# Weights of the first expert pairs broadcast by TensorE, sigmoid and softmax from Silu, and part of the recurrent stage done ahead

**Trace summary.** The page is one execution under the profiler, slowest core; times in us unless marked ns, Lnnn a source line. Parts: engine busy times, 40 slices in busy tenths (PEclk is TensorE's granted clock), DMA queues, the critical chain, the costliest instruction groups (busy, mean ns, idle before and its releaser), DMA issues. The chain is left out here.

```text
span 593.0 us, 7605 instructions; the slowest of 8 cores (581.3 to 593.0 us)
## 1 busy us (share of the span) xinstructions
PE 501.6 (85%) x2392; PEld 342.7 (58%) x2392; DVE 404.0 (68%) x975; ACT 297.7 (50%) x509; POOL 283.7 (48%) x259
## 2 busy tenths in 40 slices
PE   7899899997877999999559855869497988897895
PEld 4698577885646777865224212344275856656673
DVE  5437767874345658743598899999958856766383
ACT  2622567665503576657655863448336545323252
POOL 3231156565361456654289768889305652100133
PEclk9859999999889899999859996898798999999898
DMA  7660242440010423420143232320012410000040
GB/s 161 140 175 19 67 149 79 124 143 18 2 36 3 146 91 115 131 94 1 30 116 108 88 93 55 90 85 37 2 48 60 116 27 1 1 1 1 1 105 22
DMA packets 36316, 41.25 MB, mean 70 GB/s; under 512 B 14303, under 2 KB 21724, under 8 KB 36276
## 3 DMA queue, kind: packets, MB, share of 16 engines
q1 hardware_dynamic: 36276, 40.77, 25.0%
HBM read 40.05 MB, written 0.70 MB: 69 GB/s over the span
## 5 line engine op out<-in xcount | busy, mean ns | idle before, releaser
L941 POOL TENSOR_TENSOR mlp_hl<-mlp_h,mlp_hh 128x512 fp32r<-128x512 f32 x95 | 122.3, 1290 | 112.3 <-ACT mlp_hh L884 112.2
L884 ACT ACTIVATE mlp_hh<-mlp_h 128x512 fp32r<-128x512 f32 x95 | 59.8, 630 | 61.4 <-PE bank L969 35.7
L1908 POOL TENSOR_TENSOR ssm_dbu<-ssm_du,ssm_bs 128x512 f32<-128x512 f32 x64 | 80.6, 1288 | 14.2 <-DVE ssm_st L1846 6.9
L948 PE MATMUL bank<-minus_half,identb 128*128 128x256 bf16 x574 | 83.8, 289 | 3.0 <-POOLq L409 2.3
L967 PE MATMUL bank<-mlp_xh,f_hi 128*128 128x512 f32 x182 | 76.2, 419 | 5.4 <-ACTq L2687 2.7
L2119 PE MATMUL bank<-ssm_sc,ident 128*128 128x512 f32 x128 | 66.9, 654 | 13.8 <-POOL ssm_sc L1918 12.0
L805 DVE SCALAR_TENSOR_TENSOR bank<-bank,bu_sb,mlp_sil 128x512 f32<-128x512 f32 x64 | 48.4, 756 | 39.1 <-ACT mlp_sil L896 38.9
L969 PE MATMUL bank<-mlp_xh,f_lo 128*128 128x512 f32 x182 | 72.7, 399 | 0.0
L968 PE MATMUL bank<-mlp_xl,f_hi 128*128 128x512 f32 x182 | 72.5, 398 | 0.0
L948 PEld LDWEIGHTS bank<-minus_half,identb 128*128 128x128 bf16 x574 | 58.5, 108 | 18.4 <-issue 6.1
L817 DVE TENSOR_TENSOR mlp_h<-bank,mlp_wb 128x512 f32<-128x512 f32 x88 | 60.9, 692 | 11.1 <-issue 5.0
(11 more groups left out here) (458 smaller groups left out, 882.9 us busy)
## 6 DMA issues: line engine op xcount, KB each, us to landing
mlp_wb<-mlp_rows SPq DMA_DIRECT2D x128, 128.0 KB, 3.0
ssm_bs<-ssm_rows SPq DMA_DIRECT2D x16, 512.0 KB, 3.7
mlp_wb<-mlp_rows SPq DMA_DIRECT2D x20, 256.0 KB, 4.2
ssm_cs<-ssm_rows SPq DMA_DIRECT2D x7, 256.0 KB, 4.4
st<-in_L_ffn_w SPq DMA_DIRECT2D x3, 512.0 KB, 5.4
st<-in_L_ffn_Wg SPq DMA_DIRECT2D x2, 512.0 KB, 7.3
st<-in_L_ffn_Wu SPq DMA_DIRECT2D x2, 512.0 KB, 9.3
st<-in_L_ffn_Wd SPq DMA_DIRECT2D x2, 512.0 KB, 8.4
```

Of the source, the lines that this page charges most:

```text
L884: nc.scalar.activation(D["hh"][:, b, :], D["h"][:, b, :], ACT.Copy).then_inc(m_hh, 1)
L941: nc.gpsimd.tensor_tensor(D["hl"][:, b, :], D["h"][:, b, :], D["hh"][:, b, :].bitcast(FP32), ALU.subtract).then_inc(m_hl, 1)
L948: nc.tensor.matmul(bank[:, 0:2 * P], identb[:, :], minus_half[:, :].bitcast(BF16), start=True, stop=True)
L1908: G.tensor_tensor(D["dbu"][:, u % DBU_RING, :], D["du"][c % 2][:, blk, :], D["bs"][:, g % 2, n % GROUP, :], ALU.mult).then_inc(s_dbu, 1)
```

**Timings so far.**

- time, median of 3 runs (lowest to highest): 598.49 us (595.68 to 599.95)
- profiled execution: 594.81 us; span of the slowest core 593.0 us
- busy: TensorE, VectorE, ScalarE, GpSimd: 501.6, 404.0, 297.7, 283.7 us
- TensorE busy, 100 to 145 us (inside the first ffn0): 43.32 of 45.00 us
- TensorE busy and granted clock, 148.3 to 165 us (rnn's first part): 14.98 of 16.70 us, 0.90
- the same, 165 to 191 us (rest of rnn, opening of ffn0): 20.07 of 26.00 us, 0.93
- span of the fastest core: 581.3 us

**Task.**

```python
x = x + linear_attention(_layernorm(x))              # "lin"
x = x + L0_ffn(_layernorm(x))                        # "ffn0": 32 experts of 64, top 8, and a shared one
x = x + recurrent(_layernorm(x))                     # "rnn": h = h @ A.T + x @ B.T, y = h @ C.T
x = x + L0_ffn(_layernorm(x))
x = x + state_space(_layernorm(x))                   # "ssm"
x = x + L1_ffn(_layernorm(x))                        # "ffn1": 8 experts of 128, top 2, and a shared one
x = x + mlstm(_layernorm(x))
x = x + L1_ffn(_layernorm(x))

# L0_ffn
aff = jax.nn.sigmoid(jnp.dot(x, Wr) + br)
top_v, top_i = jax.lax.top_k(aff, 8)
top_w = top_v / (jnp.sum(top_v, axis=-1, keepdims=True) + 1e-09)
down = einsum(silu(x @ Wg[e] + bg[e]) * (x @ Wu[e] + bu[e]), Wd[e]) + bd[e]
routed = jnp.einsum('te,eth->th', w_full, down)      # w_full: top_w at top_i, else 0

# L1_ffn
scores = jax.nn.softmax(xt @ gate_w.T, axis=1)       # top 2 scale the expert's input

# recurrent: A, B and C are divided by sigma, from ten power iterations (square roots of sums)
```

**Modification.** For 32 experts, sigmoid(x) is now Silu(x)/x: VectorE replaces values near zero and forms the reciprocal, ScalarE runs Silu, VectorE multiplies. For 8 experts the softmax's exponentials, s(x)/s(-x) for the sigmoid s, become Silu(x)/Silu(-x), after a clamp away from zero; the sign cancels in the normalization. The two first pairs of ffn0 get their weights by TensorE, from a copy in which each expert's column is repeated 64 times; the DMAs of these rows go. The square roots and their two table loads move to slot 12 of the first ffn0. The norm, the transposes and the projection of rnn's first half move into slots 19 to 26 of the first ffn0; the second half's statistics move to its end.

```diff
@@ class Mlp
-                self.steps = 5 if kind == 0 else 10
+                self.steps = 10 if kind == 0 else 11
-                self.casts = 2 if kind else 0
+                self.casts = 2
-                    dve = [{0: -5, 4: 7, 5: 8}, {0: 12, 4: 25, 5: 26}]
+                    dve = [{0: -5, 3: 5, 4: 7, 5: 8}, {0: 12, 3: 23, 4: 25, 5: 26}]
-                    act = [{1: -3, 2: 3, 3: 5, 7: 10}, {1: 14, 2: 21, 3: 23, 7: 28}]
+                    act = [{1: -3, 2: 3, 3: 6, 7: 10}, {1: 14, 2: 21, 3: 24, 7: 28}]
+        RNN_AHEAD = {
+            "vector": {19: ("stats",), 21: ("xn0",), 22: ("xn1",)},
+            "gpsimd": {19: ("pow",)},
+            "scalar": {24: ("xT",), 26: ("u",)},
+            "tensor": {24: ("turn",), 26: ("bx",)}}
@@ mlp_order
             finish(m.sups - 1, m.sups - 1, 0)
-            if m.ahead:
+            if m.ahead and not m.beside:
                 for what in SSM_AHEAD_LAST.get(lane, ()):
                     m.ahead(m, what)
             finish(m.sups - 1, m.sups - 1, 1)
             if m.ahead and lane == "vector":
                 m.ahead(m, "stats", 1)
@@ mlp_vector
+                    if m.kind == 0 and st == 3:
+                        e.wait_ge(m_logits, t + 1)
+                        x = m.misc(j)[:, 0:SUP * E0].rearrange("p (k e) -> p k e", k=SUP)
+                        step(nc.vector.tensor_scalar(D["rep"][:, :, :], x, -NEAR_ZERO, None, ALU.is_ge))
+                        step(nc.vector.scalar_tensor_tensor(D["rep"][:, :, :], x, NEAR_ZERO, D["rep"][:, :, :], ALU.is_lt, ALU.mult))
+                        step(nc.vector.scalar_tensor_tensor(D["w"][:, :, :], D["rep"][:, :, :], 2 * NEAR_ZERO, x, ALU.mult, ALU.add))
+                        step(nc.vector.reciprocal(D["rep"][:, :, :], D["w"][:, :, :]))
+                    elif m.kind == 0 and st == 4:
                         e.wait_ge(m_aff, t + 1)
-                        aff = m.misc(j)[:, 0:SUP * E0].rearrange("p (k e) -> p k e", k=SUP)
+                        aff = D["w"][:, :, :]
+                        step(nc.vector.tensor_tensor(aff, D["rest"][:, :, :], D["rep"][:, :, :], ALU.mult))
@@ mlp_vector, 8 experts, stage 4
+                        step(nc.vector.tensor_scalar(D["rep"][:, :, 0:E1], D["rep"][:, :, 0:E1], -NEAR_ZERO, None, ALU.min))
@@ mlp_vector, start of the block
-                nc.vector.memset(D["h"][E0:I0, 2, :], 0.0).then_inc(m_zeros, 1)
+                e.wait_ge(m_w, m.sup0 + 1)
+                for q in range(m.casts):
+                    nc.vector.tensor_copy(D["gs"][:, q, :].rearrange("p (k a i) -> p k a i", k=SUP, a=2),
+                                          D["rest"][:, :, 2 * q:2 * q + 2, None].to_broadcast([P, SUP, 2, I0])).then_inc(m_spread, 1)
+                nc.vector.memset(D["h"][E0:I0, 2, :], 0.0).then_inc(m_spread, 1)
@@ mlp_scalar
-                    e.wait_ge(m_logits, t + 1)
-                    aff = m.misc(j)[:, 0:SUP * E0]
-                    nc.scalar.activation(aff, aff, ACT.Sigmoid).then_inc(m_aff, 1)
+                    e.wait_ge(m_top, j * m.steps + (m.step0 + 3))
+                    nc.scalar.activation(D["rest"][:, :, :], D["w"][:, :, :], ACT.Silu).then_inc(m_aff, 1)
-                    nc.scalar.activation(D["w"][:, :, 0:E1], D["rep"][:, :, 0:E1], ACT.Sigmoid)
-                    nc.scalar.activation(D["rest"][:, :, 0:E1], D["rep"][:, :, 0:E1], ACT.Sigmoid, scale=-1.0).then_inc(m_exp, 1)
+                    nc.scalar.activation(D["w"][:, :, 0:E1], D["rep"][:, :, 0:E1], ACT.Silu)
+                    nc.scalar.activation(D["rest"][:, :, 0:E1], D["rep"][:, :, 0:E1], ACT.Silu, scale=-1.0).then_inc(m_exp, 1)
@@ mlp_scalar, behind each slot's Silu
+                if m.kind == 0 and j == 0 and q < m.casts:
+                    cast_copy(q)
+            def cast_copy(q):
+                e.wait_ge(m_cast, m.cast0 + q + 1)
+                nc.scalar.activation(D["wb"][:, q, :], CAST[q][:, :], ACT.Copy).then_inc(m_row[q], m.per_row)
-            mlp_order(m, "scalar", prep, parts, nothing, (), finish)
+            mlp_order(m, "scalar", prep, parts, nothing, (), finish, lambda q: power_roots(e) if q == ROOTS_AT else None)
@@ mlp_tensor, wide
                 three(GB[b][:, :], 0, q, D["xh"][par][:, :], D["xl"][par][:, :], True, True).then_inc(m_gate, 1)
-                if j == 0 and 0 < q < 3:
-                    keep_busy(banks[5], 4)
+                if j == 0 and q < m.casts:
+                    cast(q)
+                if j == 0 and q == 2:
+                    keep_busy(MISC, 4)
@@ power_roots
+            nc.scalar.preload_act_table(ACT.Sqrt)
             e.wait_ge(p_gain, 1)
             nc.scalar.activation(rnn["norm"][:, :, :], rnn["sums"][:, :, :], ACT.Sqrt).then_inc(p_norm, 1)
+            nc.scalar.preload_act_table(ACT.Silu)
@@ lin_vector
-            opening(4, 5)
+            opening(3, 4, 5)
@@ lin_scalar
+            S.preload_act_table(ACT.Silu)
             for k in range(3):
                 hi_scalar(e, 1, k)
                 if k < 2:
                     opening(2 + k)
-            S.preload_act_table(ACT.Sqrt)
-            power_roots(e)
-            S.preload_act_table(ACT.Silu)
             opening(7)
@@ rnn_vector, rnn_scalar, rnn_tensor: the first half is taken ahead
-            rnn_turns((1, 0), stage)
+            prep("xn", 1)
-            powers_scalar(e, 0, 1, 2)
-            turned(0)
+            powers_scalar(e, 0)
             hi_scalar(e, 2, 0)
-            projected(0)
-            powers_scalar(e, 3, 4)
+            powers_scalar(e, 1, 2, 3)
             turned(1)
+            powers_scalar(e, 4)
+            projected(1)
             powers_scalar(e, 5)
-            projected(1)
-            for b in range(3):
+            powers_tensor(e, 0, 8)
+            for b in (1, 2, 3):
                 powers_tensor(e, b, 3)
-            turn_of(0)
-            keep_busy(idle, 4)
-            project(0)
-            powers_tensor(e, 3, 2)
+            turn_of(1)
             powers_tensor(e, 4, 2)
-            turn_of(1)
-            powers_tensor(e, 5, 2)
             project(1)
-            keep_busy(idle, 4)
-            powers_tensor(e, 6, 0)
+            powers_tensor(e, 5, 3)
@@ ml_scalar
+            nc.scalar.preload_act_table(ACT.Silu)
             opening(2, 4)
-            nc.scalar.preload_act_table(ACT.Silu)
             opening(7)
```

More of the change, by code:

```diff
@@ L64 @@
 ROUNDS = 11
+NEAR_ZERO = 1e-8
 EXP_AND_LN = "natural_log_exp_and_others"
@@ L199, in build @@
             mlp[n] = [mlp[n + "0"], mlp[n + "1"]]
-        inner.close()
-        inner = ExitStack()
         rnn = {n: sb("rnn_" + n, shape, FP32, inner) for n, shape in (
@@ L540, in build @@
         m_xadd = sem("m_xadd")
-        m_zeros = sem("m_zeros")
+        m_spread = sem("m_spread")
         GB, YB, MISC = banks[0:2], banks[6], banks[7]
@@ L574, in __init__ @@
                 self.sup0 = NSUP * len(calls)
-                self.casts = 2 if kind else 0
-                self.cast0 = 2 * sum(c == 1 for c in calls)
+                self.casts = 2
+                self.cast0 = 2 * len(calls)
+                self.spread0 = 3 * sum(c == 0 for c in calls)
                 self.exp0 = NSUP * sum(c == 1 for c in calls)
-                self.step0 = sum(NSUP * (5 if c == 0 else 10) for c in calls)
+                self.step0 = sum(NSUP * (10 if c == 0 else 11) for c in calls)
                 self.opening = MISC if calls else banks[6]
                 if kind == 0:
-                    dve = [{0: -5, 4: 7, 5: 8}, {0: 12, 4: 25, 5: 26}]
+                    dve = [{0: -5, 3: 5, 4: 7, 5: 8}, {0: 12, 3: 23, 4: 25, 5: 26}]
                     pe = [{1: 2, 3: 4, 7: 10}, {1: 20, 3: 22, 7: 28}]
-                    act = [{1: -3, 2: 3, 3: 5, 7: 10}, {1: 14, 2: 21, 3: 23, 7: 28}]
+                    act = [{1: -3, 2: 3, 3: 6, 7: 10}, {1: 14, 2: 21, 3: 24, 7: 28}]
                     pool = [{0: -5, 2: 4}, {0: 12, 2: 22}]
@@ L673, in mlp_order @@
                 if m.ahead:
-                    for what in SSM_AHEAD[lane].get(q, ()):
+                    for what in (RNN_AHEAD if m.beside else SSM_AHEAD)[lane].get(q, ()):
                         m.ahead(m, what)
             finish(m.sups - 1, m.sups - 1, 0)
-            if m.ahead:
+            if m.ahead and not m.beside:
                 for what in SSM_AHEAD_LAST.get(lane, ()):
@@ L717, in prep @@
                     ln_vector_norm(e, j + ln0, j + m.base)
-                elif st in (4, 5) or (st == 6 and m.kind == 1):
-                    count = [{4: 0, 5: 4}[st] if m.kind == 0 else {4: 0, 5: 2, 6: 8}[st]]
+                elif st in (3, 4, 5) if m.kind == 0 else st in (4, 5, 6):
+                    count = [{3: 0, 4: 4, 5: 9}[st] if m.kind == 0 else {4: 0, 5: 3, 6: 9}[st]]
                     def step(ins):
@@ L725, in step @@
                         e.wait_ge(m_top, j * m.steps + (m.step0 + count[0]))
-                    if m.kind == 0 and st == 4:
+                    if m.kind == 0 and st == 3:
```

(125 more changed lines are left out.)

2 lines of the change are left out of this document (1 added, 1 removed).

**After the run.** Change in run time: +1.2%.

The change makes the kernel slower: the ratio of its time to that of before is 1.0125 (95% interval 1.0098 to 1.0152), over 20 runs of each on the same chips. That is 7.4 us of the 595.45 us that before takes here (5.8 to 9.1 us). The medians of all runs are 600.87 and 595.45 us. The profiled execution took 597.5 us, the slowest core's span is 595.8 us. TensorE is busy 504.3 us (85% of the span, as before), VectorE 417.8 (before 404.0), ScalarE 289.4 (before 297.7).

A forecast was written before the change was run, and what follows sets the result against it. TensorE was taken to bound the expert blocks and chains of small operations the seams between stages; the terms summed to +0.6 us, called no change: 599 us, between 592 and 604.

The forecast's parts named there:

- The way to lose that the forecast named: Full blocks and seams: extra vector operations and table loads hold up TensorE, granted clock falls; 606 us, chance 0.10 for slower.
- The square root's two table loads inside the block are mostly hidden: +0.3: First 32-expert block: the two loads moved in with the square root are mostly hidden, costing +0.3 us.
- Recurrent stage: net -2.8: Recurrent stage's start: second half's statistics delay it 1.4 us, one half less before the first step; net -2.8 us.
- the 1.7 us of projection and transposes in the full block: Block before the recurrent stage, TensorE full: the first half's projection and four transposes move in, costing +1.7 us.
- The longer vector chain at the two seams: End of linear attention, net +1.2 us with the square root's load gone; end of recurrent stage, +1.5 us.
- The removed sigmoid loads: Both 32-expert blocks: sigmoid table loads no longer needed give back 0.8 us in all.
- +0.4 each: Start of both 32-expert blocks: two TensorE broadcasts of about 1 us each, less one filler and some waiting; +0.4 us each.
- The 8-expert block: -1.7: 8-expert block: two 1.28 us table loads around its sigmoids go, TensorE having waited 2.00 us behind them; -1.7 us.
- the +0.4 for one more operation in two openings: 8-expert block: one more operation in two openings costs +0.4 us, set against the -1.7 us.

**Why the prediction was wrong.**

The forecast was no change, 599 us, +0.6 us from a sum over the seams; the kernel became 1.25% slower, about 7.4 us. The way to lose that the forecast named, table loads that hold up TensorE in the full block and a lower clock, with a chance of 0.10, came true in part: both are seen below, the first as the largest single loss.

**The main cause** is that each of the four parts puts work where TensorE or a seam waits for it, and gets back less. By stretches between two events of one core (median of the eight cores) the sigmoid from Silu costs about 1.9 us, the square roots 1.7, the recurrent norm ahead 1.4 and the broadcast up to 1.3, 6.3 us in all. The largest single loss is 2.6 us at slot 12 of the first 32-expert block: there the square root and its two table loads (2.86 us on ScalarE) stand directly ahead of the shared expert, whose weight copy and Silu TensorE needs through VectorE, and TensorE stands still for 2.43 us. With the roots moved to slot 8 and nothing else changed, the stretch with slot 12 went from 17.52 to 14.92 us, and the one that now holds the burst stayed at 19.23; with the roots put at slot 12 of the old kernel alone, it went from 14.95 to 17.63 us and the kernel was slower by 0.63% (0.24 to 1.02%).

- **"The square root's two table loads inside the block are mostly hidden: +0.3"** failed, by 2.3 us. It treated every slot as alike. Two sigmoid loads at slot 5 had shown about 1 us exposed; next to the shared expert all but 0.3 us of the 2.86 us burst is exposed. Taking the root and its loads out of the end of lin gave back 0.9 us, so the move costs 1.7 net.
- **"Recurrent stage: net -2.8"** failed as well, by 2.5 us. The gap ahead grew by 1.53 us, as forecast (1.4), but the stretch to the first step shrank by only 1.81, where the forecast took off 4.2. It read VectorE's 5.26 us wait for the projection as time that one half less would free. TensorE, fillers included, was busy for 12.1 of that stretch's 12.9 us before (slowest core), and it stayed the bound: the second half's norm was ready at 157.08, and TensorE turned it at 162.89 behind four batches of power products, each with a round trip through ScalarE, and behind eight fillers that ended 1.2 us after the second batch was released. The clock, which the forecast's sum left out, has a share: in that stretch the granted clock was 0.73 to 0.75 on six cores of the changed kernel and 0.83 on two (10.1 us), before between 0.80 and 1.00, with 13.5 to 13.7 us on the three cores at 0.80 or 0.81. At like clock the stretch is thus some 3.4 us shorter, and about 1.6 of the missing 2.4 us go with the lower clock; that the order of TensorE's work makes the rest is read from the trace, as no run turned the norm earlier. Net -0.3 for the stage. With the 1.7 us of projection and transposes in the full block (forecast 1.7, measured 1.68) this part loses 1.4 us; with it undone, the same stretches gave 2.0 us back.
- **The longer vector chain at the two seams** was forecast at +1.2 and +1.5 us and measured +1.38 and +1.57. The size of the first is a sum of two that the forecast had lumped: with Silu alone the seam of lin grew by 2.2 us, and the roots' leaving took 0.9 off. The removed sigmoid loads gave back 1.9 us, not 0.8. So Silu for sigmoid costs about 1.9 us net; put alone into the old kernel it made it slower by 0.45% (0.13 to 0.77%).
- **"+0.4 each" at the start of the blocks** measured 0.0 and +1.29. With the DMA rows back, the second fell by 0.8. The forecast took about 1 us for eight matmuls from a row that has 0.70 us for four, which doubled is 1.4; the trace has 1.05 at full clock and 1.91 at half clock, and the first of the two broadcasts runs at half clock there. The other 0.5 us is open.
- **"The 8-expert block: -1.7"** was oversized. The table loads are gone, and on the cores with full clock the stretch from the first gate to the third down product fell only from 20.37 to 19.86 us: TensorE waits there for the softmax's chain on VectorE, still 1.51 us. Six cores of eight in the changed kernel's profile, five before, fall to half clock in the middle of that stretch, after TensorE's wait, and take 20.8 to 21.9 us for it (before 21.1 to 22.1), so the gain hardly shows in the median. Of the +0.4 for one more operation in two openings, about 0.3 shows at one: from the last addition of the mLSTM layer to the next gate product the shortest core took 14.29 us before and 14.62 after.

With the missed terms put right afterwards, +2.3 for the roots, +2.5 for the recurrent stage, +1.2 for the 8-expert block, +0.5 for the starts, and -1.1 for the sigmoid loads, the sum of +0.6 becomes +6.0 us, inside the measured 5.8 to 9.1. The ratios can't divide the 1.25% further: with the roots at slot 8, the recurrent norm back, or the rows by DMA again the kernel came to 1.0051, 1.0056 and 1.0056 of before, so undoing any one of them would give back more than half of the loss; the changed kernel was not taken again beside them. The division above is that of the stretches. A coarser measure agrees in the sum and not in the shares: from the last addition of lin to the result copy of the second 32-expert block the changed kernel's median core takes 7.1 us longer than before, and of these 1.9 go with the roots at slot 8, 3.5 with the sigmoid's own table, 0.8 with the norm back and 1.2 with the rows by DMA. These shares hold the clock too, which differs from profile to profile. The 8-expert softmax from Silu was not run by itself.

The Trainium skill, "ScalarE: Activation LUTs", section "What ACT_TABLE_LOAD costs", gives about 1283 ns for the load and about 1380 ns for a drain, 2.66 us for a switch. The trace agrees with the load and not with the switch: the load takes 1.28 us and the next activation starts 0.01 us behind it (105.30 + 1.28, then 106.59). Two switches and a square root took 2.86 us, so here a switch costs 1.3 us on ScalarE, and what the burst of 2.86 us costs the kernel lies between 0 (slot 8) and 2.6 us (slot 12).

**What to carry to other kernels.**

A block whose bounding engine is full does not hide a burst on another engine at every point: look for the slot where that engine's next work is longest or most urgent, and keep the burst away from it; four slots were worth 2.6 us here. Replacing a table function by several vector operations pays inside a full block and loses at a seam, where the table load ran in the shadow of a matmul and the vector chain stands in the open. A wait that names a result does not say that its producer is the path: before moving work ahead, look at what the in-order engine does in front of it. And a stretch is compared at like granted clock: one of 10.1 us at 0.83 took 11.1 to 11.3 us at 0.73 to 0.75.

**What the runs showed of the hardware that was not expected.**

Fillers can become the path. In the old kernel with the roots at slot 12, the 18 fillers (`keep_busy`) ahead of the weight transposes at the end of lin took, on one core at half clock and on another at full clock:

```profile
55.89 3.87 PE L948 MATMUL bank<-minus_half,identb 128*128 128x256 bf16 x18
59.60 0.60 PE L993 MATMUL bank<-ident,mlp_rest 128*32 128x128 f32 x4
```

```profile
54.50 2.12 PE L948 MATMUL bank<-minus_half,identb 128*128 128x256 bf16 x18
```

On the first core the weights were ready at 57.48 us and the transposes started at 59.60, so the fillers held them up by 2.1 us; from the last addition of lin to the first gate product the four cores like the first took 16.8 us, the other four 14.4. From 53 to 59 us the granted clock was at its lower level (1.2 GHz, 0.50) on the first core, and at 2.4 GHz (1.00) on the second, after the same small products and fillers on both.

A vector operation on 128 x 128 elements took 2.64 us where its like takes 0.28: the second carry operation of the recurrent stage, in the changed kernel.

```profile
167.34 5.19 POOL L432 TENSOR_TENSOR f_lo<-st,f_hi 128x1152 fp32r<-128x1152 f32 x2 [6.97 <-ACT f_hi L426]
...
169.97 2.64 DVE L1581 TENSOR_SCALAR rnn_carry<-rnn_U,seam_sb 128x128 f32<-128x128 f32 x1
```

It ends at 172.61 us, just behind the second of GpSimd's two subtractions (172.53); before, the copy in front of it was the one held up, 2.18 us until 167.62, where the subtractions ended at 167.53. The Trainium skill, "SBUF — State Buffer", section "SBUF: two separate sides", calls the port pair that VectorE's two-port modes share with GpSimd an exclusive lock held for a whole instruction; the trace agrees with these two durations. So the first steps came earlier, but the stretch from them to the first jump did not shrink (6.57 us before, 6.68 after).
